# A two-layer transformer block on one core: a new step plan for routing, and the shared expert in one list with its tail

### What is the reference?

```python
x = x + tanh(g_xattn[0]) * l2norm_attention(layernorm(x), ctx, ctx)     # 8-wide heads, softmax over 256
h = layernorm(x)
scores = sigmoid(h @ gate_w)                        # 32 experts
topk_w, topk_i = top_k(scores, 6)                   # divided by their sum
routed = sum over e of combine[t, e] * (silu(h @ wg[e]) * (h @ wu[e])) @ wd[e]   # F_EXP = 96
shared = (silu(h @ sg) * (h @ su)) @ sd             # F_SH = 192
x = x + tanh(g_ffn[0]) * (routed + shared)
```

### What does the change do?

The orders of the stages in the attention block are new, on all engines; the lags of routing are new (`STATS` and `NORM` a step earlier, `CHOOSE`, `RANK` and `SEND` two steps later), and the gate scores have four buffers. In the second block only steps 23 to 26 run ahead, with 8 weight splits. All that is left of choices, ranks, count and tables is then in one list with the shared expert's 16 tiles and the other 24 splits. The ranks have a PSUM bank of their own, and `gated` is written over `silu`. The sends stay in their order on GpSimd.

```diff
-            staggered(flat([(2, high), (0, squares), (3, fill)]) + [(AHEAD + 2, SUMMED, lambda t: add_parts(nc.gpsimd, pool, t))]
-                      + route.gpsimd(pool), 7, STEPS)
+            staggered(flat([(3, fill)]) + [(AHEAD + 2, SUMMED, lambda t: add_parts(nc.gpsimd, pool, t))]
+                      + flat([(2, high), (0, squares)]) + route.gpsimd(pool), 7, STEPS)
...
-                if w == 0:
+                if w == 1:
                     stages += scores_of_route
-                if w == 2:
+                if w == 4:
                     stages += ranks_of_route
...
+                if w == 1:
+                    stages += rstds
...
                 if w == 5:
-                    stages += flat([(0, keep_turned)])
-                if w == 6:
-                    stages += rstds
-                if w == 7:
-                    stages += copies
+                    stages += flat([(0, keep_turned)]) + copies
...
-            r0, r1, r2, r3, r4, r5 = route.vector(dve)
-            staggered(flat([(0, norm)]) + r0 + flat([(3, low)]) + r1 + flat([(2, scale)]) + r2 + flat([(AHEAD + 2, finish)]) + r4
-                      + flat([(1, floor)]) + r5 + r3, 0, STEPS)
+            first, second = route.vector(dve)
+            staggered(flat([(AHEAD + 2, finish), (1, floor), (0, norm), (3, low), (2, scale)]) + first + second, 0, STEPS)
...
-    STATS, NORM, CHOOSE, RANK, SEND = 8, 10, 14, 15, 16
+    STATS, NORM, TURN, CHOOSE, RANK, SEND = 7, 9, 10, 16, 17, 18
+    r_middle = TURN + 1 + NT
+    LOGITS = 4
...
-    ranks = c.ps[:, 7, D + P:D + P + CT * EXPERTS].rearrange("p (t e) -> p t e", e=EXPERTS)
+    ranks = c.ps[:, 6, 0:CT * EXPERTS].rearrange("p (t e) -> p t e", e=EXPERTS)
...
             if t >= CT:
                 pe.wait_ge(s.exp_ready, t // CT)
-            if t >= 5:
...
             if ch == 0:
                 pe.wait_ge(s.made, 14)
+                pe.wait_ge(floored_ready, NT)
+            else:
+                pe.wait_ge(s.ranks_read, ch)
             pe.wait_ge(s.run_ready, CT * (ch + 1))
-            pe.wait_ge(s.exp_ready, min(ch + 2, CH))
...
-        return [(NORM + 1, NT, score)], per_chunk(RANK, rank), [(NORM, NT, turn)]
+        return [(TURN + 1, NT, score)], per_chunk(RANK, rank), [(TURN, NT, turn)]
...
-            if ch >= 2:
-                act.wait_ge(s.step, 15 * (ch - 2) + 2)
-            nc.scalar.activation(exp_z[:, ch % 2, :, :], logits, ACT.Exp, scale=-1.0).then_inc(s.exp_ready, 1)
+            if ch >= LOGITS:
+                act.wait_ge(s.step, 15 * (ch - LOGITS) + 2)
+            nc.scalar.activation(exp_z[:, ch % LOGITS, :, :], logits, ACT.Exp, scale=-1.0).then_inc(s.exp_ready, 1)
...
-        return per_chunk(STATS + last(0), rstd), per_chunk(NORM + 1 + last(0), exponential), [(NORM, NT, keep_turned)]
+        return per_chunk(STATS + last(0) + 1, rstd), per_chunk(TURN + 1 + last(0), exponential), [(TURN, NT, keep_turned)]
...
-        return ([(NORM, NT, norm)] + per_chunk(R, place_keys), per_chunk(C, sigmoid) + per_chunk(R, largest_keys),
-                per_chunk(C, largest) + per_chunk(R, match), [(STATS, NT, stats)],
-                per_chunk(C, strike) + per_chunk(R, list_weights), per_chunk(C, weigh))
+        return ([(STATS, NT, stats)] + per_chunk(C, sigmoid) + per_chunk(C, largest) + per_chunk(C, strike) + per_chunk(C, weigh)
+                + per_chunk(R, place_keys) + per_chunk(R, largest_keys), [(NORM, NT, norm)] + per_chunk(R, match)
+                + per_chunk(R, list_weights))
...
-        DURING = 16
...
-        silu = route.wide[:, 0:2 * F_SH].rearrange("p (r f) -> p r f", r=2)
-        gated = route.wide[:, 2 * F_SH:4 * F_SH].rearrange("p (r f) -> p r f", r=2)
+        silu = route.wide[:, EXPERTS * NT:].rearrange("p (r f) -> p r f", r=2)
+        gated = silu
...
-        turn = lambda t: c.ps[:, t % 2, 0:D].rearrange("p (k w) -> p k w", k=KT)
+        turn = c.ps[:, 0, 0:D].rearrange("p (k w) -> p k w", k=KT)
         gu = lambda t: c.ps[:, 2 + t % 2, 0:2 * F_SH]
         at = lambda t: c.ps[0:F_EXP, 4 + t % 2, 0:2 * P].rearrange("p (n w) -> p n w", n=2)
-        acc = lambda t: c.ps[:, 6 + t % 2, 0:D]
-        rest_of = lambda stages: staggered(stages, begin, max(steps_of(stages), begin + 1))
+        acc = lambda t: c.ps[:, 1 + 6 * (t % 2), 0:D]
+        MIDDLE, SPLIT = route.middle, 8
+        first_part = lambda stages: staggered(stages, begin, MIDDLE)
+        second_part = lambda stages: [(at - MIDDLE, n, f) for at, n, f in stages]
+        DONE = route.last_rank - MIDDLE
...
-                if t >= 2:
-                    pe.wait_ge(xt_ready, t - 1)
+                if t >= 1:
+                    pe.wait_ge(xt_ready, t)
...
-            rest_of(scores + ranks + turns)
-            route.count_tensor(pe)
-            route.place_tensor(pe)
-            pe.wait_ge(s.packing, 7)
-            staggered([(1, NT, gate_up), (3, NT, down), (2, NT, turn_act), (0, NT, turn_x)])
+            first_part(scores + ranks + turns)
+            staggered([(1, NT, gate_up)] + second_part(ranks) + [(DONE, 1, lambda _: route.count_tensor(pe)), (3, NT, down),
+                      (2, NT, turn_act), (0, NT, turn_x), (DONE + 3, 1, lambda _: route.place_tensor(pe))])
...
-                    act.wait_ge(gated_ready, t - 1)
+                    act.wait_ge(a_turned, t - 1)
...
-            rest_of([(begin, DURING // 2, lambda n: high(2 * n))] + rstds + exps + [(begin, DURING // 2, lambda n: high(2 * n + 1))]
-                    + copies)
+            first_part([(begin, SPLIT // 2, lambda n: high(2 * n))] + rstds + exps + [(begin, SPLIT // 2, lambda n: high(2 * n + 1))]
+                       + copies)
             nc.scalar.preload_act_table(ACT.Silu)
-            LEFT = (EXPERTS - DURING) // 2
-            staggered([(0, LEFT, lambda n: high(DURING + 2 * n)), (1, NT, curve), (3, NT, keep_y),
-                       (0, LEFT, lambda n: high(DURING + 1 + 2 * n)), (2, NT, keep_act), (0, NT, keep_x), (4, NT, store)])
+            LEFT = (EXPERTS - SPLIT) // 2
+            staggered([(0, LEFT, lambda n: high(SPLIT + 2 * n)), (1, NT, curve), (3, NT, keep_y),
+                       (0, LEFT, lambda n: high(SPLIT + 1 + 2 * n)), (2, NT, keep_act), (0, NT, keep_x), (4, NT, store)])
...
-                if t >= 2:
-                    dve.wait_ge(a_turned, t - 1)
...
-            half = len(groups) // 2
-            rest_of(sum(groups[:half], []) + [(begin, DURING // 2, lambda n: low(2 * n))] + sum(groups[half:], [])
-                    + [(begin, DURING // 2, lambda n: low(2 * n + 1))])
-            route.place_vector(dve)
-            route.pack_vector(dve)
-            LEFT = (EXPERTS - DURING) // 2
-            staggered([(0, LEFT, lambda n: low(DURING + 2 * n)), (1, NT, multiply), (0, LEFT, lambda n: low(DURING + 1 + 2 * n))])
+            first_part(groups[0] + [(begin, SPLIT // 2, lambda n: low(2 * n))] + groups[1]
+                       + [(begin, SPLIT // 2, lambda n: low(2 * n + 1))])
+            LEFT = (EXPERTS - SPLIT) // 2
+            staggered([(1, NT, multiply), (0, LEFT, lambda n: low(SPLIT + 2 * n))] + second_part(groups[0])
+                      + [(0, LEFT, lambda n: low(SPLIT + 1 + 2 * n))] + second_part(groups[1])
+                      + [(DONE + 1, 1, lambda _: route.place_vector(dve)), (DONE + 4, 1, lambda _: route.pack_vector(dve))])
```

More of the change, by code:

```diff
@@ L228, in head_attention @@
         SLOTS = 4
-        route = route_parts(nc, ctx_of_route, c, i)
+        floored_ready = ctx_of_route.enter_context(nc.semaphore("floored_ready"))
+        route = route_parts(nc, ctx_of_route, c, i, floored_ready)
         x_ready = route.x_ready
@@ L250, in head_attention @@
         xn_ready, square_ready, sums_ready = sem("xn_ready"), sem("square_ready"), sem("sums_ready")
-        floored_ready, inverse_ready, log_ready = sem("floored_ready"), sem("inverse_ready"), sem("log_ready")
+        inverse_ready, log_ready = sem("inverse_ready"), sem("log_ready")
         unit_ready, high_ready, split_ready = sem("unit_ready"), sem("high_ready"), sem("split_ready")
@@ L340, in fill @@
             def fill(t, r4):
-                if isinstance(t, int) and t <= 4:
-                    pool.wait_ge(turned_out, t // 2 + 1 if t < 4 else NT // 2)
+                if t % 2 == 0:
+                    pool.wait_ge(turned_out, t // 2 + 1)
                 if past(t, SLOTS):
@@ L674, in flat, with route_parts @@
     return [(lag, NT, lambda t, f=f: f(t, t % 4)) for lag, f in stages]
-def route_parts(nc, ctx, c, i):
+def route_parts(nc, ctx, c, i, floored_ready):
     sb, sem = scope(nc, ctx)
@@ L690, in route_parts @@
     r.xt = xt
-    small = sb("small", [P, 4, CT, EXPERTS])
-    exp_z, comb, key = small[:, 0:2, :, :], small[:, 2, :, :], small[:, 3, :, :]
+    small = sb("small", [P, LOGITS + 2, CT, EXPERTS])
+    exp_z, comb, key = small[:, 0:LOGITS, :, :], small[:, LOGITS, :, :], small[:, LOGITS + 1, :, :]
     slots = sb("slots", [P, NT, TOP], I32)
```

(31 more changed lines are left out.)

### What did one profiled run look like?

The page is one execution under the profiler, slowest core; times in us unless marked ns, Lnnn a source line. Parts: engine busy times, 40 slices in busy tenths (PEclk is TensorE's granted clock), DMA queues, the critical chain, the costliest instruction groups (busy, mean ns, idle before and its releaser), DMA issues. The chain is left out here.

```text
span 965.8 us, 16200 instructions
## 1 busy us (share of the span) xinstructions
PE 710.3 (74%) x4569; PEld 474.3 (49%) x4569; DVE 536.1 (56%) x1350; ACT 415.7 (43%) x795; POOL 344.6 (36%) x433
## 2 busy tenths in 40 slices
PE   2798986697611544869999999970495989969997
PEld 1332322122210222548888888860253768747775
DVE  5567654545568511115656666544798547864443
ACT  2597775454213422324445444430224445363222
POOL 4655433343267730005555555561112032120000
PEclk9698887555555676969999999985655989979999
DMA  5223322251158775134554545508853000000001
GB/s 175 83 83 98 123 61 96 96 186 52 46 174 228 216 206 141 38 93 140 152 152 142 165 143 153 146 7 318 264 211 140 0 1 1 0 1 1 22 22 43
DMA packets 98797, 106.69 MB, mean 110 GB/s; under 512 B 33718, under 2 KB 87051, under 8 KB 98081
## 3 DMA queue, kind: packets, MB, share of 16 engines
q1 hardware_dynamic: 85376, 77.82, 27.2%
q0 software_dynamic: 10752, 25.84, 7.3%
q10 hardware_dynamic: 2592, 2.10, 0.7%
HBM read 67.17 MB, written 47.13 MB: 118 GB/s over the span
## 5 line engine op out<-in xcount | busy, mean ns | idle before, releaser
L1192 POOL DMA_INDIRECT yt_dram<-XS,target x128 | 125.9, 984 | 176.6 <-ACT XS L1277 113.3
L443 ACT ACTIVATE probs<-ps 128x1024 f32<-128x1024 f32 x128 | 125.3, 1028 | 48.7 <-PE ps L386 47.0
L401 PE MATMUL ps<-probs,vals 128*32 128x256 f32 x1024 | 105.7, 496 | 31.7 <-DVE part L511 31.7
L754 POOL DMA_INDIRECT xs_dram<-XS,slots x96 | 98.7, 1028 | 72.7 <-DVE XS L897 44.7
L653 PE MATMUL ps<-big,xh 128*128 x256 | 77.7, 303 | 6.7 <-issue 6.7
L654 PE MATMUL ps<-big,xh 128*128 x256 | 73.4, 287 | 0.0
L655 PE MATMUL ps<-big,xl 128*128 x256 | 71.6, 280 | 0.0
L386 PE MATMUL ps<-q,k 32*128 32x256 f16 x512 | 60.2, 322 | 4.3 <-ACT probs L443 2.9
L1286 DVE TENSOR_TENSOR xl<-ps,xh 128x512 fp32r<-128x512 f32 x64 | 44.3, 692 | 26.6 <-ACT xh L1256 25.7
L1046 PE MATMUL ps<-shared_w,xt 128*128 128x384 f32 x64 | 33.1, 652 | 34.5 <-ACT xt L1082 34.5
L653 PEld LDWEIGHTS ps<-big,xh 128*128 128x128 f32 x256 | 50.4, 197 | 14.4 <-issue 14.3
(11 more groups left out here) (273 smaller groups left out, 1788.5 us busy)
## 6 DMA issues: line engine op xcount, KB each, us to landing
XS<-xs_dram SPq DMA_DIRECT2D x128, 134.5 KB
parts_in<-yt_dram SPq DMA_DIRECT2D x16, 768.0 KB, 5.6
xs_dram<-xs_dram SPq DMA_DIRECT2D x32, 134.5 KB
split_dram<-split SPq DMA_DIRECT2D x16, 256.0 KB
k<-split_dram SPq DMA_DIRECT2D x64, 64.0 KB, 2.3
q<-split_dram SPq DMA_DIRECT2D x64, 64.0 KB, 2.3
raw<-L_ffn_wg SPq DMA_DIRECT2D x32, 96.0 KB, 2.6
raw<-L_ffn_wu SPq DMA_DIRECT2D x32, 96.0 KB, 2.7
```

The costliest lines, as they stand in the source:

```text
L401: mm = nc.tensor.matmul(mix(r)[32 * j:32 * j + 32, mine // 2, :], vals[:, r4, k, mine, j, :], probs[:, w - k + j // 2, j % 2, k, :], start ...
L443: nc.scalar.activation(probs[:, w, :, :, :], scores(w % 2), ACT.Exp, scale=ALPHA).then_inc(exped, 1)
L754: nc.gpsimd.indirect_dma_start(out=c.xs_dram, out_offset=bass.IndirectOffsetOnAxis(ap=slots[:, t, j:j + 1], axis=0), in_=c.XS[:, t, :], in ...
L1192: nc.gpsimd.indirect_dma_start(out=c.yt_dram, out_offset=bass.IndirectOffsetOnAxis(ap=target[:, s // 2 % META, s % 2 * 2 + n:s % 2 * 2 + n ...
```

### How fast was the old version?

| | us |
|---|---|
| median of three runs (962.86 to 967.74) | 966.79 |
| the profiled execution's own time | 967.52 |
| its span | 965.8 |
| TensorE busy (share of the span) | 710.3 (74%) |
| VectorE busy | 536.1 (56%) |
| ScalarE busy | 415.7 (43%) |
| GpSimd busy | 344.6 (36%) |
| `probs` exponentials (L443), 128 of them | 125.3 |
| row sends `xs_dram` (L754), 96 of them | 98.7 |
| weight splits on VectorE (L1120), 32 of them | 26.4 |

### What was expected?

It took TensorE's idle time, about 23 us, to bound the attention gain, and weight loads to pace the dispatch block. 966.8 - 17 (attention) - 6 (dispatch) = 943.8 us; predicted 944 us, between 926 and 958.

### Did it help?

Faster: a run takes 7.7% less time than it did.

| | before | after |
|---|---|---|
| median, us | 966.91 | 891.38 (888.63 to 897.28) |
| the profiled execution's span | 965.8 | 890.2 |
| TensorE busy | 710.3 | 676.0 |
| VectorE busy | 536.1 | 535.4 |
| mean granted clock of TensorE | 0.801 | 0.865 |

The ratio is 0.9235 (95% interval 0.9181 to 0.9288), 75.5 us faster. The forecast was 944 us, with a range from 926 to 958. A granted clock of 0.50 is the lower of TensorE's two levels (1.2 GHz) and 1.00 the upper (2.4 GHz); a figure between them is a mean over a stretch that had both.

A forecast was written before the change was run, and what follows sets the result against it.

The forecast's parts named there:

- The mechanism in the attention block: Attention block: VectorE idles 40.4 us for TensorE's ranks, TensorE 26.2 us for `part`; `finish` first in each step gains 17 us.
- the ceiling: Attention block: TensorE idle 7.0 in 40 us, about 23 us in 132 us, bounds the gain; three quarters taken, 17 us.
- The second block: Dispatch block, 274 to 417 us: weight loads set the pace; 137 us for 143, a gain of 6 us.
- The other side: Long list: twelve steps take 9 us instead of 7.0, attention gives nothing; about 985 us; chance of slower 0.06.
- the forecast's own sum: Dispatch block: eight splits with four routing steps, about 25 us, then twelve steps with two splits each, 84 us.

### Why the prediction had the direction right and the size wrong

The kernel took 891.38 us for 966.91. The main cause is the order of VectorE's stages in the attention block: `finish`, which frees the bank that TensorE needs next, now stands ahead of every routing stage that may wait for another engine. With that order alone the kernel before took 922.96 us; the kernel after with the old order (and the ranks' old place on TensorE) took 954.38, in one run. The other engines' new places in the step are the second part: without them the kernel after took 913.56. The single list of the second block, in which routing, its tables, the shared expert and the weight splits run together, is the third: without it, 903.11. The gains depend on each other: VectorE's order is worth 43.4 us put in first and 63.0 taken out last, and with it and the new lags, but the other engines' old orders, tiles 0 to 7 of the 16 took 78.4 us, about as before, where the order alone had them at 63.7.

**The mechanism in the attention block was right, and named one of two waits.** It was forecast that TensorE waits for VectorE's `part`, which `finish` makes, because VectorE waits for TensorE's ranks first. The first wait fell from 26.2 to 1.9 us in tiles 7 to 14, the second from 40.4 to 4.3. The wait left out is that of routing's norm for ScalarE's `rstd`, which also stood ahead of `finish`: 37.2 us in tiles 0 to 14 before and 6.0 after, and 20.4 of it in tiles 0 to 7, where no wait for ranks is listed. With VectorE's old order put back into the kernel after it was this wait that held up `finish`, for 40.4 us in tiles 7 to 14, and the ranks took 4.7.

**The step that failed is the ceiling.** The forecast took TensorE's idle time of one window, 7.0 in 40 us, as "the ceiling of what a better order gives", 23 us of which 17 were taken. The block gave 61.6. The idle time of tiles 7 to 14 was sized nearly right: 28.9 us stood there, and 25.3 of them went. Two terms were missing. TensorE's busy time in the same tiles fell by 27.0 us (93.8 to 66.8), at a clock of 0.88 for 0.57; the forecast had read 0.50 as given, though the kernel after with the old second block, in the same stages' order, had these tiles at a mean of 1.00. And tiles 0 to 7, which the window left out, gave 16.5 us. Against that, the end of the block took 7.2 us more, with 80 more matmuls in it. Over the whole block TensorE's idle time fell by 32.8 us and its busy time by 28.8.

The clock did not give this by itself. Filling a part of the gaps of the kernel before with repeated products raised the clock of tiles 0 to 7 from 0.91 to 0.98, and they took 79.2 us for 79.9. It is with the waits gone that TensorE's own work sets the pace, and then its clock counts: with VectorE's order alone tiles 7 to 14 had 4.8 us of idle time left, and at a clock of 0.69 they took 86.7 us, where the kernel after took 70.4 at 0.88.

**Why the clock was higher is shown in part.** In the kernel before it first fell in tiles 0 to 7 behind a single gap of 3.60 us, in which TensorE waited for `part` (the kernel after has no such gap there). The columns are the window, its length, TensorE's busy time (count), those of its weight loads, VectorE, ScalarE and GpSimd, then the granted clock, the DMA share and GB/s:

```profile
85.00:90.00 5.00, 1.40 (x20) 0.49 (x24) 4.85 (x9) 2.62 (x3) 1.10 (x4) 1.00 0.40 127
90.00:95.00 5.00, 5.00 (x34) 1.29 (x27) 4.90 (x9) 3.28 (x4) 4.44 (x5) 0.50 0.28 81
...
195.00:200.00 5.00, 5.00 (x41) 1.29 (x38) 1.27 (x5) 2.31 (x3) 3.21 (x4) 0.50 0.25 87
...
215.00:220.00 5.00, 5.00 (x40) 1.80 (x36) 0.00 (x0) 2.90 (x4) 0.00 (x0) 0.50 0.31 121
```

That a wait between bursts of matmuls sets TensorE back to the low clock is what the Trainium skill says in "TensorE: Matmul & The Clock Gate", section "HAM oscillation — how this bites in real kernels"; the trace agrees, with 3.6 us idle and 0.50 behind it, and so does that of the kernel with VectorE's order alone, with 3.79 us idle and 0.50 behind it. By the same page of the Trainium skill, Part 1, sustained activity brings the full rate back; here the trace differs: from 195 to 220 us TensorE was busy in all 25 us (by the profile, in which the ends of matmuls are modelled) and stayed at 0.50, and with VectorE's order alone it did so for 55 us. In the kernel after the clock fell behind a gap of only 1.00 us; in a kernel with the same code up to there it did not fall behind 1.01 us. The repeated products raised TensorE's busy time by 15.0 us, left the clock of tiles 7 to 14 at 0.58 (0.57 before), and cost 2.9 us. So gaps of 3.60 and 3.79 us stand ahead of the falls in these two kernels, but what holds it down later, and why a short gap does it once and not another time, stays open.

**The second block was right in kind and short in size.** Forecast: the loads and splits of the weights set the pace, and fewer bare steps of the shared expert are left behind them, 137 us for 143. Measured: 133.9 for 144.8. The splits came every 3.3 us (before 3.2), and ScalarE's half of them waited 71.3 us for the weight loads (before 68.4):

```profile
L1121 DVE TENSOR_TENSOR big<-raw,big x32: 814/818/837, 217.3 to 320.2; 128x640 fp32r<-128x640 f32 x32
...
L1049 PE MATMUL ps<-shared_w,xt x64: 486/590/1009, 241.3 to 338.3; 128*128 128x384 f32 x64
```

From the last split to the first load of the expert tiles there were 39.5 us before and 26.2 after, 13.3 us less; the splits themselves took 2.8 us longer. The forecast had 28 us for these 26.2. Put back alone, the old plan of this block took 150.4 us in place of 133.9, and 5.6 more than before; the new lags leave it 66 of the 96 row sends for 54, and that this is the reason was not tried apart.

**The other side did not come.** That each step with two splits would take 9 us instead of 7.0, with nothing gained in attention, was priced at 985 us. At 3.3 us a split such a step took 6.6 us. The splits ended 107.7 us into the block, against 109 by the forecast's own sum.

### What carries over to other kernels?

In a list of stages that runs in order on each engine, put first what frees another engine's next buffer, and behind it what may wait for another engine in the same step; a wait ahead of it also stops the engine that needs the buffer (here 40.4 us of waits on VectorE stood with 26.2 on TensorE). Look for every wait ahead of it, not only the longest. Where the granted clock of TensorE is low in a stretch full of waits, its idle time is no ceiling for what a better order gives: price the same work also at the full clock, by rows of the same kernel. And compare by marks of the work, not by one window.

### What did the runs show of the hardware?

- In the kernel before, TensorE was busy in all of 25 us (195 to 220 us) and stayed at a granted clock of 0.50; with VectorE's order alone that held for 55 us (155 to 210 us). With three more reciprocals a tile on VectorE in tiles 4 to 7 of the kernel after, the clock was back at 1.00 at 135 us, after 20 us of busy windows.
- Two profiles with the same code up to the second block had the same gap of 1.0 us at 172 us: one clock fell to 0.50 there, and the other stayed at 1.00 until the window from 190 us. The second block began 6.1 us apart.
- Eight weighing matmuls took 0.64 us in a row at a clock of 1.00 and 1.08 us at 0.50.
- Twenty more small matmuls a tile in the kernel before, 15.0 us of added busy time, cost 2.9 us.
